# Incidence of one graph moved to ScalarE, zero matmuls among the score matmuls, and new orders on all engines

### Which function is being tuned?

```python
# layer 0, d = 256
Xw = X @ Wv + bv
e = leaky_relu(sj[None, :] + si[:, None] + ab, 0.2)    # sj, si = Xw @ aw halves
alpha = A * exp(e);  transition = alpha / (alpha.sum(-1) + 1e-12)
H = X @ Wk[0] + bk[0] + T(X) @ Wk[1] + bk[1] + T(T(X)) @ Wk[2] + bk[2]   # T: transition @
x = layernorm(x + relu(H))
# layer 1
H = (adj != 0);  w = adj[0];  Dn = 1 / (H @ w);  Be = 1 / H.sum(0)
def conv(x, W, b): return Dn * (H @ (Be * (H.T @ (x @ W.T)))) + b
h = layer_norm(relu(conv(x, W1, b1)), gamma, beta)
out = layernorm(x + conv(h, W2, b2) + x)
```

### What does the change do?

ScalarE makes `inc` of the first graph in two passes, sign in place and then square, instead of one comparison on VectorE. VectorE's comparisons for the second graph move ahead of its first-hop output. TensorE gets three zero matmuls of 512 columns before the transpose of the score vectors and two before the score weights. ScalarE issues the loads of the first `xt` before its table load. The lists of all engines are reordered.

```diff
@@ TensorE
             def vector_columns():
+                fill(3)
                 pe.wait_ge(vec_loaded, 3 * DMA)
...
             def score_weights():
+                fill(2)
                 pe.wait_ge(vcols_done, 1)
...
-            project_first(0, 1, 0)
-            project_first(1, 1, 2, 3)
+            project_first(0, 0)
+            project_first(1, 0)
+            project_first(0, 2, 3)
+            project_first(1, 3, 2)
             vector_columns()
-            project_first(1, 0)
+            project_first(1, 1)
             score_constant()
             score_weights()
-            project_first(0, 2)
+            project_first(0, 1)
             add_hop_biases()
-            project_first(2, 0)
             project_y2(0, 0, 1, 2, 3)
-            project_first(2, 1, 2)
+            project_first(2, 0, 1)
             transpose_si(0)
-            project_first(0, 3)
-            project_first(2, 3)
+            project_first(2, 2, 3)
@@ ScalarE
+            def incidence(c):
+                act.wait_ge(adj_loaded[0], DMA)
+                nc.scalar.activation(adj_in[0][:, c, :], adj_in[0][:, c, :], ACT.Sign).then_inc(sign_done, 1)
+                act.wait_ge(sign_done, c + 1)
+                nc.scalar.activation(inc[0][:, c, :], adj_in[0][:, c, :], ACT.Square).then_inc(inc_done[0], 1)
...
+            load_first_xt()
             load_table()
-            load_first_xt()
...
             alpha_hi(1, 2)
+            alpha_hi(1, 3)
             v_part_hi(0)
-            alpha_hi(1, 3)
+            incidence(0)
+            incidence(1)
+            incidence(2)
             v_part_hi(1)
-            x1_part_hi(0, 0, 1)
+            x1_part_hi(0, 0)
+            incidence(3)
             w1_part_hi()
-            x1_part_hi(0, 2, 3)
+            x1_part_hi(0, 1, 2, 3)
@@ VectorE
+            alphas(1, 2)
+            alphas(1, 3)
             alpha_lo(1, 0, 1)
-            alphas(1, 2)
             first_hop(0)
-            alphas(1, 3)
-            incidence(0, 0)
             alpha_lo(1, 2)
             v_part_lo(0, 0)
-            incidence(0, 1)
             alpha_lo(1, 3)
-            incidence(0, 2, 3)
             v_part_lo(0, 1, 2, 3)
+            incidence(1, 0, 1, 2, 3)
             first_hop(1)
             second_hop(0, 0)
...
```

More of the change, by code:

```diff
@@ L169, in gnn_resnorm @@
         inc_done, inc_t_done, be_steps = (sem2(n) for n in ("inc_done", "inc_t_done", "be_steps"))
-        dn_steps = sem("dn_steps")
+        dn_steps, sign_done = sem("dn_steps"), sem("sign_done")
         m_hi_done, m_lo_done, ut_hi_done, ut_lo_done, z_done, h_done, ht_hi_done, ht_lo_done = (
@@ L534, in _ @@
             nodes_of_m(1)
-            hidden(0, 0, 1)
             transpose_w2()
-            hidden(0, 2, 3)
+            hidden(0, 0, 1, 2, 3)
             hidden(1, 0, 1, 2)
             transpose_h(0, 0)
+            transpose_h(1, 0)
+            transpose_h(0, 1)
+            transpose_h(1, 1)
             hidden(1, 3)
[L541 to L544, removed]
             hidden_out(0, 0)
             hidden_out(1, 0)
-            hidden_out(0, 1)
+            transpose_h(0, 2)
             transpose_h(1, 2)
             transpose_h(1, 3)
+            transpose_bw()
             transpose_h(0, 3)
-            transpose_bw()
+            hidden_out(0, 1)
             hidden_out(1, 1)
             hidden_out(0, 2)
+            hidden_out(1, 2)
             hidden_out(0, 3)
-            hidden_out(1, 2)
             hidden_out(1, 3)
@@ L711, in _ @@
             y2_part_hi(0, 0)
+            y2_part_hi(0, 1)
             next_x_hi(0)
-            y2_part_hi(0, 1)
-            next_x_hi(1)
             y2_part_hi(0, 2)
             y2_part_hi(0, 3)
+            next_x_hi(1)
             score_row(0)
@@ L719, in _ @@
             scores(0, 1)
+            scores(0, 2)
             exps(0, 0)
+            exps(0, 1)
             y2_part_hi(1, 0)
+            exps(0, 2)
             y2_part_hi(1, 1)
-            scores(0, 2)
-            exps(0, 1)
+            scores(0, 3)
             y2_part_hi(1, 2)
             y2_part_hi(1, 3)
+            exps(0, 3)
             alpha_hi(0, 0)
-            scores(0, 3)
-            exps(0, 2)
-            exps(0, 3)
             alpha_hi(0, 1)
@@ L737, in _ @@
             exps(1, 0)
+            scores(1, 2)
             exps(1, 1)
-            scores(1, 2)
+            scores(1, 3)
+            exps(1, 2)
+            exps(1, 3)
             alpha_hi(1, 0)
             alpha_hi(1, 1)
-            exps(1, 2)
-            scores(1, 3)
             xw_out(0)
@@ L746, in _ @@
             xw_out(2)
-            exps(1, 3)
             xw_out(3)
             alpha_hi(1, 2)
+            alpha_hi(1, 3)
             v_part_hi(0)
-            alpha_hi(1, 3)
+            incidence(0)
+            incidence(1)
+            incidence(2)
             v_part_hi(1)
-            x1_part_hi(0, 0, 1)
+            x1_part_hi(0, 0)
+            incidence(3)
             w1_part_hi()
-            x1_part_hi(0, 2, 3)
+            x1_part_hi(0, 1, 2, 3)
             x1_part_hi(1, 0, 1, 2, 3)
@@ L759, in _ @@
             ut_part_hi(0)
+            w2_centre()
             ut_part_hi(1)
-            w2_centre()
             w2_part_hi()
+            relu_h(1, 0)
             relu_h(0, 0)
             relu_h(0, 1)
+            relu_h(1, 1)
             ht_part_hi(0, 0)
-            relu_h(1, 0)
-            relu_h(1, 1)
             relu_h(0, 2)
             ht_part_hi(1, 0)
-            ht_part_hi(0, 1)
             relu_h(1, 2)
             ht_part_hi(1, 1)
-            ht_part_hi(0, 2)
+            ht_part_hi(0, 1)
             relu_h(1, 3)
             relu_h(0, 3)
+            bw_out()
             ht_part_hi(1, 2)
+            ht_part_hi(0, 2)
             ht_part_hi(0, 3)
             ht_part_hi(1, 3)
-            bw_out()
             hw_part_hi(0, 0)
@@ L782, in _ @@
             hw_part_hi(0, 2)
+            hw_part_hi(1, 0)
             hw_part_hi(0, 3)
-            hw_part_hi(1, 0)
             hw_part_hi(1, 1)
@@ L1040, in _ @@
             constants()
+            x_lo(0)
             wb_part_lo(0)
-            x_lo(0)
             wb_part_lo(1)
             x_lo(1)
+            x_lo(2)
             vector_columns()
-            x_lo(2)
             bk_lo()
@@ L1050, in _ @@
             score_w_lo()
-            y2_part_lo(0, 0)
-            xw_out(0)
-            y2_part_lo(0, 1, 2)
+            incidence_t(0, 0)
+            y2_part_lo(0, 0, 1, 2)
             score_parts(0)
@@ L1057, in _ @@
             next_x_lo(0)
+            xw_out(0)
             xw_out(1)
-            incidence_t(0, 0)
+            xw_out(3)
             incidence_t(1, 0)
[L1061 to L1064, removed]
             incidence_t(0, 1)
             xw_out(2)
-            y2_part_lo(1, 1)
+            alphas(0, 0)
+            incidence_t(0, 2)
+            y2_part_lo(1, 0, 1)
             alphas(0, 1)
-            y2_part_lo(1, 2, 3)
+            y2_part_lo(1, 2)
@@ L1070, in _ @@
             score_parts(1)
-            incidence_t(1, 2)
[L1072 to L1079, removed]
+            y2_part_lo(1, 3)
+            alphas(0, 2)
+            alphas(0, 3)
+            alpha_lo(0, 0)
+            incidence_t(0, 3)
+            alpha_lo(0, 1, 2, 3)
+            incidence_t(1, 1)
+            alphas(1, 0)
@@ L1094, in _ @@
             second_hop(0, 0)
-            v_part_lo(1, 0, 1)
+            v_part_lo(1, 0)
+            residual(0, 0)
             second_hop(0, 1)
+            v_part_lo(1, 1)
+            statistics(0, 0, 0)
+            residual(0, 1)
             v_part_lo(1, 2)
-            residual(0, 0)
+            statistics(0, 0, 1)
             v_part_lo(1, 3)
-            residual(0, 1)
-            statistics(0, 0, 0)
-            statistics(0, 0, 1)
             second_hop(0, 2)
+            second_hop(0, 3)
@@ L1104, in _ @@
             mean(0, 0, 0)
-            second_hop(0, 3)
+            residual(0, 2)
             mean(0, 0, 1)
-            residual(0, 2)
             residual(0, 3)
+            statistics(0, 0, 2)
             second_hop(1, 0)
+            mean(0, 0, 2)
             x1_out(0, 0)
             residual(1, 0)
-            statistics(0, 0, 2)
+            statistics(0, 0, 3)
             second_hop(1, 1)
-            mean(0, 0, 2)
-            statistics(0, 0, 3)
+            x1_part_lo(0, 0)
+            x1_out(0, 1)
@@ L1116, in _ @@
+            mean(0, 0, 3)
             residual(1, 1)
+            second_hop(1, 2)
             statistics(0, 1, 0)
-            x1_out(0, 1)
-            x1_part_lo(0, 0)
+            x1_out(0, 2, 3)
             statistics(0, 1, 1)
-            mean(0, 0, 3)
-            mean(0, 1, 0)
-            second_hop(1, 2)
+            x1_part_lo(0, 1)
             second_hop(1, 3)
             residual(1, 2)
-            incidence(1, 0)
-            x1_out(0, 2)
-            x1_part_lo(0, 1)
+            mean(0, 1, 0)
@@ L1129, in _ @@
```

(83 more changed lines are left out.)

### What does the profiler show before the change?

One profiled execution on the slowest core, in us unless ns is written; L12 is line 12 of the kernel. 1 busy time (PEld: TensorE's weight loads), 2 busy tenths in 40 slices (PEclk: granted clock), 3 DMA queues, 4 the chain that ended last, 5 costly groups with the idle time before them and its releaser, 6 DMA issues.

```text
span 120.4 us, 2730 instructions; the slowest of 8 cores (116.8 to 120.4 us)
## 1 busy us (share of the span) xinstructions
PE 109.2 (91%) x753; PEld 101.4 (84%) x753; DVE 96.7 (80%) x266; ACT 59.4 (49%) x123; POOL 23.8 (20%) x43
## 2 busy tenths in 40 slices
PE   1999999999999699995999999999999999999900
PEld 1898996989998699994998888888999999999900
DVE  1226359999985979999999999979999993779961
ACT  4344073999999023024445616307976146540640
POOL 4000000000000000245310000000005979822540
PEclk9999599999999999999999999999999999999996
DMA  1899999970287789200000000000000000000055
GB/s 49 203 237 324 287 336 289 143 181 14 25 214 274 166 304 185 65 0 0 0 0 5 0 3 0 0 0 0 3 5 0 0 8 3 0 0 5 0 174 174
DMA packets 7570, 11.06 MB, mean 92 GB/s; under 512 B 507, under 2 KB 3972, under 8 KB 7556
## 3 DMA queue, kind: packets, MB, share of 16 engines
q1 hardware_dynamic: 7124, 10.36, 31.9%
q10 hardware_dynamic: 432, 0.52, 1.5%
HBM read 9.84 MB, written 1.05 MB: 90 GB/s over the span
## 4 chain that ended last, share of the span: by engine, by line
PE 69%; issue 8%; DMA 7%; DVE 6%; ACT 3%; POOL 3%; DVEq 1%; POOLq 1%; ACTq 0%; SPq 0%
PE banks L269 60%; DMA adj_in<-adj 7%; PE banks L281 4%; PE banks L302 2%; ACT attn L630 1%; PE banks L286 1%; POOL rstd L1251 1%; DVE big_lo L796 1%; DVE mean_var L949 1%; ACT attn L625 1%; DVE inc_t L873 1%; POOLq L30 1%; DVE xw L944 1%; PE banks L297 1%; DVE xw L937 1%
## 5 line engine op out<-in xcount | busy, mean ns | idle before, releaser
L1251 POOL TENSOR_TENSOR rstd<-mean_var,minus_half 128x2 f32<-128x2 f32 x12 | 8.5, 709 | 88.4 <-DVE mean_var L949 88.2
L565 ACT ACTIVATE one_hi<-xw 128x256 fp32r<-128x256 f32 x16 | 6.2, 417 | 10.6 <-DVE xw L927 5.4
L269 PE MATMUL banks<-two_hi,big_hi 128*128 128x258 f32 x32 | 9.1, 285 | 1.1 <-DVE big_lo L796 1.1
L269 PE MATMUL banks<-two_hi,inc 128*128 128x258 f32 x32 | 8.1, 291 | 1.4 <-DVE two_lo L796 1.4
L565 ACT ACTIVATE two_hi<-x 128x256 fp32r<-128x256 f32 x8 | 3.4, 419 | 12.0 <-DVE x L959 12.0
L269 PE MATMUL banks<-w_hi,big_hi 128*128 128x256 f32 x32 | 9.2, 287 | 0.0
L269 PE MATMUL banks<-one_lo,big_hi 128*128 128x256 f32 x32 | 9.0, 283 | 0.0
L269 PE MATMUL banks<-one_hi,big_lo 128*128 128x256 f32 x32 | 9.0, 283 | 0.0
L269 PE MATMUL banks<-one_hi,big_hi 128*128 128x256 f32 x32 | 9.0, 283 | 0.0
L269 PE MATMUL banks<-two_hi,big_lo 128*128 128x258 f32 x32 | 9.0, 281 | 0.0
L269 PE MATMUL banks<-w_lo,big_hi 128*128 128x256 f32 x32 | 9.0, 281 | 0.0
(11 more groups left out here) (146 smaller groups left out, 381.6 us busy)
## 6 DMA issues: line engine op xcount, KB each, us to landing
adj_in<-adjt SPq DMA_DIRECT2D x4, 512.0 KB, 9.4
adj_in<-adj SPq DMA_DIRECT2D x2, 1024.0 KB, 7.8
x_in<-x SPq DMA_DIRECT2D x2, 512.0 KB, 12.8
out<-xw SPq DMA_DIRECT2D x4, 256.0 KB, 2.2
xw<-L_gnn_Wk SPq DMA_DIRECT2D x4, 128.0 KB, 4.6
attn<-xt SPq DMA_DIRECT2D x2, 256.0 KB, 6.3
w_row<-adj SPq DMA_DIRECT2D x2, 256.0 KB, 11.7
attn<-L_gnn_W SPq DMA_DIRECT2D x1, 512.0 KB, 10.1
```

The costliest lines, as they stand in the source:

```text
L269: last = nc.tensor.matmul(to, left, right, start=(start and t == 0), stop=(stop and t == len(terms) - 1))
L565: nc.scalar.activation(dst, src, ACT.Copy, scale=scale).then_inc(signal, 1)
L1251: nc.gpsimd.tensor_tensor(rstd[n][g][:, b], mean_var[n][g][:, b, 1], minus_half[:, b], ALU.pow).then_inc(rstd_done[n][g], 1)
```

### How fast was the old version?

| | before |
|---|---|
| time, median of 2 runs | 121.31 us (120.91 to 121.72) |
| profiled execution, its own time | 121.92 us |
| its span, slowest core (others) | 120.4 us (116.8 to 119.4) |
| TensorE busy | 109.2 us, 91% |
| VectorE busy | 96.7 us, 80% |
| ScalarE busy | 59.4 us, 49% |
| GpSimd busy | 23.8 us, 20% |

### What was expected?

TensorE was taken to set the time, busy for 109.2 of 120.4 us. Gains of 0.3 + 1.1 + 0.4 = 1.8 us led to a forecast of 119.5 us, between 117.7 and 121.5.

### What happened to the run time?

Run time went up by 0.68%.

| | before | after |
|---|---|---|
| time, median | 121.31 us | 122.03 us |
| ratio after / before | | 1.0068 (95%: 1.0051 to 1.0085) |
| profiled execution, its own time | 121.92 us | 122.19 us |
| span of its slowest core (others) | 120.4 us (116.8 to 119.4) | 120.7 us (117.7 to 120.3) |

What follows compares the result with a forecast made beforehand.

Steps and rivals of the forecast that it cites:

- step 4: Everywhere else in the kernel: the earlier load of xt and the other reorderings were counted as nothing.
- Step 1: TensorE, 12 to 15 us: zero matmuls hold the clock, saving 1.4 us for 1.15 us of work; net about 0.3 us.
- Step 2: TensorE's 1.09 us gap before 40.09 us: should go with the first graph's incidence on ScalarE; 1.1 us gained.
- Step 3: TensorE's gap before the edge products: fewer and earlier incidence passes on VectorE shorten the layer-norm chain; 0.4 us gained.
- The way to no gain that was named: VectorE stands at the second graph's adj until 44.5 us or later; second hop starts 2 us late, time 122.5 us.

### Why was the prediction wrong?

**Main cause.** The loss is in the new orders, not in the new work. With the zero matmuls and the ScalarE incidence in the old orders the kernel took 0.9982 (0.9944 to 1.002) of the time before, and with the new orders on the same chip 1.0057 (1.0017 to 1.0098): about 0.9 us. The stage that lost most is the second hop, and its cause is on VectorE. The second graph's four incidence passes stand ahead of the first hop's output, which is what the second hop of that graph needs. VectorE waits there for adj (2.01 us on the profiled core; its load was asked for at 34.94 us and the first pass began at 42.69), then spends 1.3 us on the passes. The second hop grew from 11.50 to 12.14 us on average in the first profile of the changed kernel and to 12.29 in the second, 13.19 us on the worst core. With only those four passes put back behind the second hop, it was 11.51 us on every core.

The growth follows the delay core by core. The second hop does not start late, since its first half works on the first graph. What counts is how long after its first matmul VectorE begins the output: 0.34 us in the old orders. In three profiles with the passes ahead (the changed kernel twice, and once without its zero matmuls) delays of 0.36 to 0.91 us left the hop at 11.50 us, 1.53 gave 12.07, 2.07 gave 12.60 and 2.66 gave 13.19. Of the 24 cores 21 had a delay of over 0.97 us, and each paid what was beyond that, within 0.02 us; the other three paid nothing.

In the time this placement is worth less than the hop shows. With the passes back behind the second hop the edge products took 10.54 instead of 10.10 us, so by the stages only 0.2 us of 0.6 was won. Where the orders ahead of the first hop were put back as well it was 0.4 us of 0.8 (ratio 1.0024 against 1.0057, intervals that overlap). The rest of the 0.9 us, about 0.5 us, lies in the edge products and behind them, as step 4 tells.

The chain of waits of the changed kernel, slowest core, shows the load and what hangs on it:

```profile
34.94 7.65 DMA adj_in<-adj
42.69 0.16 DVE inc L890
...
47.60 0.14 DVE one_lo L807
```

The Trainium skill, page "PSUM — Partial Sum Buffer", section "Engine vs sequencer instructions", states that the queues of ScalarE, VectorE and GpSimd are strictly first in, first out. By that rule one early pass that waits for its load holds all behind it, and the trace agrees: on the profiled core the output of the first hop, ready to be read at about 42.1 us, was begun by VectorE at 44.03 us.

**Step 1, the clock: the stretch was not gone.** The forecast took a loss of 1.4 us at half clock as gone, against 1.15 us for five zero matmuls, and counted 0.3 us gained. Added alone to the kernel before they gave 1.0005 (0.9964 to 1.0046): nothing that shows. They brought the share of a core's executions at low clock (a mean granted clock under 0.983) down from 42% to 9%, but did not end them, and the cores that held the clock took 0.88 us longer. Since the time is the slowest of eight cores, a rare slow stretch still sets it in many executions, and then the zero matmuls come on top. In the profiled execution of the changed kernel half of the cores still showed the stretch.

**Step 2, the gap at 39 us: right in mechanism, too large.** The forecast was that VectorE would no longer stand at adj with a remainder queued behind that TensorE wants, for 1.1 us. The gap went on every core: the first hop takes 12.95 us at most instead of 14.27. But only three of eight cores had a wait there (1.09, 0.36 and 0.22 us). With the ScalarE incidence alone added to the kernel before, the ratio is 0.9945 (0.9892 to 0.9999), some 0.7 us and anything from nothing to 1.3, where the forecast took the 1.1 us of one core in one execution.

**Step 3, the gap before the edge products: wrong.** The forecast gave 0.4 us for four passes that VectorE no longer makes and for making the second graph's earlier. The four passes were worth nothing there: with the first graph's moved to ScalarE and nothing else changed, the wait stayed at 1.45 us. The second graph's passes were put at a place where VectorE was the engine awaited. The waits of TensorE in that stage went from 1.44 to 1.58 us on the profiled core (1.02 + 0.19 + 0.37), and the second hop got its own.

**Step 4, the other orders counted as nothing: wrong.** The stretch from the first transpose of h to the second edge products grew from 16.48 to 16.61 us on average, and those products from 7.66 to 7.74 us; in six profiles with the new lists behind the node products the averages were 16.55 to 16.67 and 7.73 to 7.74 us, in five with the old ones 16.48 and 7.66 to 7.67. With the orders ahead of the first hop and the place of the second graph's passes both put back the kernel was still at 1.0024, against 0.9982 with the two new parts in the old orders. Its edge products took 10.54 us against 10.12, the stretch behind them 16.67 against 16.48, the second edge products 7.74 against 7.66. What in the lists costs the 0.42 us of edge products stays open; the likely place is the new layer-norm order on VectorE, with TensorE's four waits at 1.95 us once the passes are back in it, but no kernel changed that order alone. A kernel with only the later lists put back does not say it either: it had GpSimd's old list as well, in which two doubling passes stand ahead of a step that the edge products wait for, took 1.5 us more in the edge products, and came to 1.0235. The intervals of 1.0024 and 0.9982 overlap, so the size of this remainder is not firm.

**The way to no gain that was named** is the one that happened, and it had no term in the sum: VectorE standing at the second graph's adj ahead of the first hop's output. It was put at a second hop 2 us late and a time of 122.5 us. The hop did not start late but took longer, by 0.6 to 0.8 us on average and by 1.7 us at most. The forecast had VectorE stand until 44.5 us or later, from the last alpha of the old order, behind which the load was asked for at 37.73 us. The new order makes the last alphas earlier: the load was asked for at 34.94 us, and VectorE stood until 42.7 us in the first profile, 43.2 in the second. That the time it named, 122.5 us, is near the measured 122.03 is partly luck, since other stages lost too.

**Where the forecast gain went.** On the profiled slowest core the second hop starts 1.06 us earlier than before and the edge products 0.04 us later. The gain of the removed gap is spent inside the next stage.

The Trainium skill, page "ScalarE: Activation LUTs", section "Table sets: the hidden batching unit", states that ScalarE loads functions in named sets and that a function from another set costs another load. Had sign or square needed another set than exp, that could have been a rival cause. The trace has one table load of 1.28 us, as before, so this was no part of the loss.

### What carries over to other kernels?

Before moving a pass ahead of an awaited one on an in-order engine, take the landing time of its load from the trace on all cores, corrected for what the new order does to its request, and set it beside the time at which the awaited work must start; here passes saved elsewhere did not pay for a wait at the head of the queue. Where the metric is the slowest of many cores, take each term from the worst core and from how often it is the worst: 1.1 us on one core of one execution was some 0.7 us in the time, and work added to all cores to save a stretch on some came to nothing. Undo an order on all engines or on none: lists that were drawn up together may not work in parts, as the GpSimd list here did not.

### What did the runs show of the hardware that was not expected?

- In two profiles, of kernels with part of the orders put back and both on one chip, all four cores of die 0 were granted a clock of 0.81 at 30 to 32 us, while die 1 kept 1.00, but for two of its cores at 0.90 and 0.92 in the second. The first hop took 14.0 to 14.3 us on die 0 instead of 12.9. The Trainium skill, page "TensorE: Matmul & The Clock Gate", section "Seeing it yourself", states a peak-current limit that puts a whole die at 13/16 of the clock, 0.8125, when three of its cores run dense matmuls. The level in the trace agrees. When it comes and goes does not: in the profile of the changed kernel all eight cores ran the same dense matmuls at 1.00 in that window, and on the chip with the 0.81 the clock of die 0 was back at 1.00 by 42 us (in the window 42 to 45), with TensorE busy throughout, though the page has the limit hold while the load lasts.
- The tail behind the last matmul, with the same instructions in it, ranged from 5.77 to 6.83 us over the cores of one execution with both new parts in the old orders, and from 5.73 to 5.98 us in the kernel before (from the end of the last matmul to the end of the core's span). What sets it was not tried.
- Five zero matmuls of about 0.23 us each made low clock rarer but did not end the half-clock stretch, although they stood right among the one- and two-column matmuls: on core 0 the stretch began at about 13.1 us with them (clock 1.00 in 12.0 to 13.0, 0.65 in 13.0 to 13.5, 0.50 behind) and at about 12.2 us before (1.00 in 11.0 to 12.0, 0.61 in 12.0 to 13.0).
